# Order of the four weight loads in SyncE's queue: w2a and w2b first, then w1a and w1b

## The edit

In each step of stage B SyncE issues its four loads in another order. Each load keeps its own semaphore waits; the queue works in order.

```diff
                 if first or second:
                     (a, new_a, b, new_b), (a2, new_a2, b2, new_b2) = read_table(t, c)
-                if first:
-                    load_w1a(t, c + 2, a, new_a)
                 if second:
                     load_w2a(t, c + 1, a2, new_a2)
                     load_w2b(t, c + 1, b2, new_b2)
                 if first:
+                    load_w1a(t, c + 2, a, new_a)
                     load_w1b(t, c + 2, b, new_b)
```

## The program it belongs to

```python
x = x + gnn(layernorm(x), adj, ...)          # adj @ h, two 128x128 matrices, relu, skips
z = layernorm(x)
idx, probs = top2(z @ Wg.T + bg)             # softmax over the two best scores
out = 0
for e in range(8):
    h = relu(z @ W1[e].T + b1[e])            # 128 -> 512
    y = h @ W2[e].T + b2[e]                  # 512 -> 128
    out += combine[:, e] * y                 # zero unless e is one of the row's two
x = x + z + out
```

## Baseline

| | |
|---|---|
| time, median of 3 runs | 748.39 us (746.74 to 748.92) |
| profiled execution: its own time | 747.79 us |
| profiled execution: span | 745.6 us |
| TensorE busy (PE) | 715.8 us, 96% of the span |
| VectorE (DVE), ScalarE (ACT), GpSimd (POOL) busy | 627.7, 443.5, 450.1 us |
| TensorE's share of the chain that ended last | 73% |
| mean granted TensorE clock | 0.984 |

### One profiled run, no edit

How to read it: one execution, slowest core, us unless ns; L and a number is a source line. 1 busy time by engine, 2 the same in 40 slices (tenths; PEclk the granted TensorE clock), 3 DMA queues, 4 the chain that set the end, 5 groups by cost and what they waited for, 6 DMA issues and landing times.

```text
span 745.6 us, 24807 instructions
## 1 busy us (share of the span) xinstructions
PE 715.8 (96%) x6295; PEld 692.9 (93%) x6311; DVE 627.7 (84%) x3778; ACT 443.5 (59%) x1508; POOL 450.1 (60%) x555
## 2 busy tenths in 40 slices
PE   7999999998699999999999999999999999999995
PEld 5999999997299999999999999999999999999995
DVE  6999999998888888888888888888788888877773
ACT  7999999995054444444444444444444444445994
POOL 4477777777645555555554555555567666664886
PEclk9999999999699999999999999999999999999998
DMA  5455555531422313133153432434752325462563
GB/s 167 128 154 154 154 155 152 150 116 56 134 75 85 121 37 102 39 100 100 37 165 114 150 108 92 148 101 128 219 161 83 98 64 153 132 202 68 97 120 42
DMA packets 46356, 86.89 MB, mean 117 GB/s; under 512 B 11024, under 2 KB 14864, under 8 KB 46272
## 3 DMA queue, kind: packets, MB, share of 16 engines
q1 hardware_dynamic: 29232, 55.47, 25.7%
q0 software_dynamic: 17040, 30.47, 14.4%
HBM read 183.76 MB, written 19.33 MB: 272 GB/s over the span
## 4 chain that ended last, share of the span: by engine, by line
PE 73%; DVE 20%; ACT 3%; issue 2%; DMA 1%; POOLq 0%; POOL 0%; SPq 0%; DVEq 0%; ACTq 0%
PE bank L1344 19%; PE bank L1321 18%; PE bank L1353 15%; PE bank L1329 15%; DVE xstat L770 3%; DVE ystat L785 3%; DVE rows_s L834 3%; PE bank L1307 2%; DVE rows_s L865 2%; PE bank L1287 2%; DVE mv L778 1%; DVE top L857 1%; DVE mv L792 1%; DVE coef L814 1%; ACT root L635 1%
## 5 line engine op out<-in xcount | busy, mean ns | idle before, releaser
L724 ACT ACTIVATE h_a<-bank,w1a 128x128 f32<-128x128 f32 x512 | 146.1, 368 | 245.1 <-PE bank L1321 245.1
L592 POOL DMA_INDIRECT out_rows<-y_s,xin x128 | 125.8, 983 | 159.4 <-DVE y_s L1145 149.2
L1153 DVE TENSOR_SCALAR h_b<-bank,w1b 128x128 f32<-128x128 f32 x512 | 144.2, 345 | 26.1 <-PE bank L1329 26.1
L559 POOL DMA_INDIRECT routed_rows<-rows_s,place_i x128 | 123.6, 965 | 59.5 <-issue 29.6
L575 POOL DMA_INDIRECT xin<-routed_rows,place_in x128 | 125.2, 978 | 44.1 <-issue 44.1
L1344 PE MATMUL bank<-w2a,h_a 128*128 128x128 f32 x1024 | 135.8, 276 | 2.4 <-issue 2.2
L1321 PE MATMUL bank<-xT,w1a 128*128 128x128 f32 x1024 | 135.3, 275 | 0.4 <-ACT xT L734 0.4
L1353 PE MATMUL bank<-w2b,h_b 128*128 128x128 f32 x1024 | 135.3, 275 | 0.3 <-DMA w2b<-in_w 0.3
L1329 PE MATMUL bank<-xT,w1b 128*128 128x128 f32 x1024 | 135.3, 275 | 0.0
L1344 PEld LDWEIGHTS bank<-w2a,h_a 128*128 128x128 f32 x1024 | 124.6, 192 | 3.6 <-issue 3.0
L1321 PEld LDWEIGHTS bank<-xT,w1a 128*128 128x128 f32 x1024 | 124.6, 192 | 0.7 <-ACT xT L734 0.7
(11 more groups left out here) (159 smaller groups left out, 1279.5 us busy)
## 6 DMA issues: line engine op xcount, KB each, us to landing
w2a<-in_w SPq DMA_DIRECT2D x128, 320.0 KB
w2b<-in_w SPq DMA_DIRECT2D x128, 320.0 KB
w1a<-in_w SPq DMA_DIRECT2D x128, 258.0 KB
w1b<-in_w SPq DMA_DIRECT2D x128, 258.0 KB
x_in<-in_x SPq DMA_DIRECT2D x32, 256.0 KB
adj_in<-in_adj SPq DMA_DIRECT2D x32, 256.0 KB
w2x<-in_w SPq DMA_DIRECT2D x7, 320.0 KB
routed_rows<-rows_s,place_i POOLq DMA_INDIRECT x128
```

The source lines that it names most:

```text
L559: pool.indirect_dma_start(out=routed, out_offset=bass.IndirectOffsetOnAxis(ap=place_i[:, r, b:b + 1], axis=0), in_=rows_s[:, r, b, :].bitc ...
L592: pool.indirect_dma_start(out=out, out_offset=bass.IndirectOffsetOnAxis(ap=xin[:, r, META_ID:META_ID + 1].bitcast(I32), axis=0), in_=y_s[: ...
L724: last = nc.scalar.activation(h_a[:, p, k * P:(k + 1) * P], ps_ha[p][:, k * P:(k + 1) * P], ACT.Relu, bias=b1[:, H + k:H + k + 1])
L1153: last = nc.vector.tensor_scalar(h_b[:, p, k * P:(k + 1) * P], ps_hb[p][:, k * P:(k + 1) * P], w1b_s[p][:, H + k:H + k + 1], 0.0, ALU.add, ...
```

## Measured

Change in run time: -0.34%.

The changed kernel takes 746.7 us, the median of 20 runs (744.15 to 748.3), against 748.76 us before (20 runs, 746.74 to 752.41). The medians differ by 2.1 us. The ratio estimated from all runs is 0.9966 with a 95% interval of 0.9954 to 0.9978, which is 2.5 us less, between 1.6 and 3.4. The change made the kernel faster by about a third of a per cent.

What follows compares the result with a forecast made beforehand. TensorE was taken to bound stage B, so only its waits for weight tiles could change: 2.5 us idle plus about 0.16 us at each of six places, 3.5 us, taken from 748.4 gives 744.9 us, range 743.4 to 747.8.

Steps and rivals of the forecast that it cites:

- TensorE's late blocks on w2a and w2b are waits for weights: Stage B, main tiles: TensorE idles for weight tiles, 2.2 us in five places for w2a, 0.3 us in one for w2b.
- w2a would be issued over a microsecond earlier: SyncE's queue: w2a and w2b go about 0.8 us earlier plus w1a's issue, exceeding every delay seen.
- the tile it had read: Stage B before the change: block on w2a due at 583.34, started at 584.08, 0.74 us late, 0.58 us shown as idle.
- Being behind w1a makes w2a late: SyncE's old order: next tile's w2a stands behind w1a, whose issue waits for ScalarE's h_a, 0.83 us each, 121 times.
- Nearly all of which should go: Stage B: of 3.5 us lost, 2.5 us idle plus about 0.16 us at each of six places, nearly all disappears.
- w1a behind both loads: SyncE's new order: 15 w1a reloads each 0.4 us late would lose 6 us, leaving about 751 us.
- The range and the chances: Whole kernel: 743.4 to 747.8 us; faster 0.66, within 0.3% 0.28, slower 0.06.

## Afterwards

### Why the prediction was right, and what it missed

**Main cause.** In the old order the reload of w2a goes out late, after SyncE's wait for h_a (ScalarE's relu, after which w1a's buffer is free) and after w1a, which is wanted one block later: typically 3.3 us before TensorE needs it, and some reloads took longer. At five blocks TensorE stood idle for w2a; at four of them a reload of w1a stood just ahead in the queue, at the fifth (246.37 us) a w1a that was skipped. Measured over the 127 steps from the second main tile to the first extra tile (the stretch), such waits, with one on w2b, cost 4.2 us: 471.84 us against 467.68 with the reloads left out of the new order. The change takes w2a and w2b out from behind w1a, and no wait for either is left there. But it puts w1a behind w2b as well, and this costs 2.3 us again (469.94 less 467.68): two blocks on w1a come 1.69 and 0.44 us late, and each makes the block after it a little later too. What remains is the 1.9 us that the stretch lost. In the runs it is 746.7 us against 748.76.

**TensorE's late blocks on w2a and w2b are waits for weights: right.** With the reloads left out and the old order kept, the stretch fell from 471.84 to 468.03 us and no block on w2a was late for a load; the kernel took 743.79 us.

**w2a would be issued over a microsecond earlier: right.** The prediction added the 0.8 us that SyncE waited for ScalarE's h_a to w1a's own issue. For the tile it had read, the reload of w2a was issued 3.31 us before its block was due, and after the change 4.82 us, 1.51 us more. It also counted on going ahead of w1a's bytes. No run separates the two, and going earlier could be enough by itself: the blocks that were late before started at most 4.12 us after the issue of w2a, and after the change every reload in the stretch had at least 4.19 us.

**Being behind w1a makes w2a late: right only in part.** 15 reloads of w2a stood right behind a reload of w1a, all but one with about 3.3 us in hand, and ten of their blocks started on time; four were late with TensorE idle, and a fifth by 0.14 us without idle time. So the old order leaves too little time, and something else decides where that shows. In two of the four places w1b and w2b were reloading too. In the place that the prediction read (the block at 584.08 us) they were not: SyncE's transfers moved 54 packets in the half microsecond before 582.5 us and only 21 in the 1.25 us after it, so the block waited for a few last packets. Why these lagged stays open.

**It is w2a's place that counts: not said by the prediction, shown by the runs.** With w2a alone moved ahead of w1a the kernel took 745.09 us (0.995). With w2b alone moved ahead it took 752.94 us (1.0056), and the waits for w2a grew from 2.2 to 4.8 us. There w2a mostly went out 3.23 us before its block was due, and 2.98 and 2.96 us before in the two places where w2b, w1a and w2a all reload in one step; these two blocks were the latest, by 1.81 and 1.11 us.

**"Nearly all of which should go": mis-sized.** The prediction forecast 744.9 us from a loss of 3.5 us, summed from TensorE's idle time (2.5 us) and 0.16 us more for each of six late blocks. The loss was a little larger, 4.2 us. The 3.5 is right for those six; the rest is the block that was late without idle time (0.14 us) and about 0.08 us more at the block after each late one. The gain was smaller: 1.9 us in the stretch, 2.5 (1.6 to 3.4) by the ratio. The removal was complete. What was mis-sized is the cost that takes part of it back, w1a's later place: the sum has it at nothing, though the prediction named it beside the sum and left room for it in the range. It was 2.3 us in the stretch.

**w1a behind both loads: named as the way to the other side, and real, but small.** The prediction priced it at 15 reloads each 0.4 us late, 6 us. (The first expert changes 15 times in the stretch; each change reloads both buffers, so there are 30 reloads of w1a.) Two came late, by 1.69 and 0.44 us, 2.1 us together. Both stand where the second expert and then the first change in neighbouring tiles, so that w1b, w2a, w2b and w1a all reload within 3 us (2.69 us from the first issue to the last in the worse place). In that place w1a was issued 3.99 us before its block was due and needed 5.68. With w2b put behind w1a it had 4.64 us at that place and the block started on time. So w1a's load itself was quicker there: the 0.65 us that its issue gained is less than the 1.69 us of lateness. With that order the whole stretch was 467.68 us, the same as without any reload. So the bytes were not too many, only out of order.

The Trainium skill bears on this in "DMA: Bandwidth & Descriptors", section "Queues, rings and completion order": SyncE's transfers use one row of rings, and each of the transfer engines takes the entries of its ring in order, though a later one may finish its write before an earlier one. The traces fit this and don't prove it: both late blocks on w1a had a reload of w2b just ahead in the queue, and in the worse place w1a landed sooner once w2b stood behind it. For w2a the earlier issue alone could explain as much. How the bytes of two loads share the engines no run shows.

**The range and the chances.** 746.7 us lies inside 743.4 to 747.8, in its upper half, where the loss on w1a was to push it. Faster by over 0.3% was called likeliest, and it came at 0.34% by the ratio, just over the line; the interval, 0.22 to 0.46%, holds the line, and the medians alone give 0.28%. That it fell on this side was luck.

### What to carry to other kernels

Issue the loads of one queue in the order in which their data is wanted, counted over all tiles in flight: here w2a of the next tile, w1a of the one after, w2b of the next, w1b. Look at the steps in which loads really move data, not at the average step, and when a load is moved forward, ask which load now stands behind it and how many microseconds it has left. When the expected gain is smaller than what stage A varies from run to run, compare the distance between two events that enclose the stage, not the spans.

### What the runs showed of the hardware that was not expected

An issue moved by about 1 to 1.5 us decides whether TensorE waits, although SyncE has slack in nearly every step (with the change 151.0 us of waiting for h_b in 125 times, 1.2 us each): the time that counts runs from issue to landing. That time varies from one reload to the next. Of the reloads of w2a with a reload of w1a just ahead, one held its block until 4.05 us after its issue (580.03 to 584.08), while ten blocks started on time, nine of them some 3.3 us after the issue. A reload of w1a with three reloads ahead held its block for 5.68 us. A load whose condition is false costs SyncE 0.07 us in place of 0.34, so the last of several reloads is also issued later: with the change w1a went out 4.80 us before its block in a quiet step (214.39 to 219.19) and 3.99 us before its block was due in the place with four reloads.
